# Two attention layers on one core: all engines' queues in a new order, and one wait of the exps on an earlier sum

### Which function is being tuned?

```python
def L0(x, adj):                      # 8 heads, head size 32
    q, k, v = x @ Wq + bq, x @ Wk + bk, x @ Wv + bv      # split into heads
    logits = where(adj > 0, q @ k.T / sqrt(32), -1e9)
    return relu(softmax(logits) @ v @ Wo + bo)
def L1(x, adj):
    h = x @ W.T
    e = leaky_relu(h @ a1 + (h @ a2).T, 0.2)
    return elu(softmax(where(adj == 0, -1e9, e)) @ x)
x = layernorm(x + L0(x, adj))        # x: (16, 512, 256), adj: (16, 512, 512)
x = layernorm(x + L1(x, adj))
```

### Which lines change?

No operation is added or taken away. `M_ORDER`, and the loop bodies of all five engines, get a new order of calls; the loop starts at slot -3 instead of -4, since the calls of a slot were rotated. Each queue still serves the same sixteen batches. In `weights`, the exps of a group's fourth unit (t = 3) now wait for GpSimd's sum over the second unit (which last read that probability buffer) instead of the sum over the third; the waits of the other units are the same as before. `add_keys` calls a helper `sum_keys` that emits the same instruction. The sync queue's calls stand in the same cyclic order, merely rotated.

```diff
-FIRST, LAST = -4, 20
+FIRST, LAST = -3, 20
...
         M_ORDER = (
-            ("v", 1, 0), ("av", 0, -3), ("den", 0, -1), ("f2", 0, -2), ("av", 1, -3), ("qk", 0, 1),
-            ("max", 0, 0), ("qk", 1, 1), ("v", 0, 1), ("pT", 0, -2), ("pT", 1, -2), ("den", 1, -1),
-            ("pT", 2, -2), ("pT", 3, -2), ("qk", 2, 1), ("wo", 0, -1), ("wo", 1, -1), ("max", 1, 0),
-            ("qk", 3, 1),
+            ("pT", 3, -3), ("wo", 0, -2), ("max", 1, -1), ("wo", 1, -2), ("qk", 3, 0), ("v", 1, 0),
+            ("av", 0, -3), ("den", 0, -1), ("f2", 0, -2), ("av", 1, -3), ("qk", 0, 1), ("max", 0, 0),
+            ("qk", 1, 1), ("v", 0, 1), ("pT", 0, -2), ("den", 1, -1), ("pT", 1, -2), ("qk", 2, 1),
+            ("pT", 2, -2),
         )
...
+        def added(b, u, j):
+
+            g, t = divmod(u, NT)
+            return add_done, b * ADDS + (g * 3 + t - 1) * HG + j + 1
...
# ScalarE, weights(b, u, j)
                 if b * UNITS + u > 1:
                     act.wait_ge(pv_done, b * UNITS + u - 1)
-                if t == 0:
-                    read = b * ADDS + (g * 3 - 2) * HG + j + 1
-                elif t == 1:
-                    read = b * ADDS + (g * 3 - 1) * HG + j + 1
-                else:
-                    read = b * ADDS + (g * 3 + t - 2) * HG + j + 1
-                if read > 0:
-                    act.wait_ge(add_done, read)
+                last = b * UNITS + u - 2
+                if last >= 0:
+
+                    lb, lu = divmod(last, UNITS)
+                    act.wait_ge(*added(lb, max(lu % NT, 1) + lu // NT * NT, j))
...
# GpSimd, loop body
-    add_keys(s - 2, 6, 3); add_keys(s - 2, 7, 0); add_keys(s - 2, 7, 1); add_keys(s - 2, 7, 2)
-    add_keys(s - 2, 7, 3); add_keys(s - 1, 1, 0); add_keys(s - 1, 1, 1); add_keys(s - 1, 1, 2)
-    add_keys(s - 1, 1, 3); add_keys(s - 1, 2, 0); deviation2(s - 4); add_keys(s - 1, 2, 1)
-    low_max(s - 1, 1); add_keys(s - 1, 2, 2); add_keys(s - 1, 2, 3); deviation1(s - 2)
-    add_keys(s - 1, 3, 0); add_keys(s - 1, 3, 1); add_keys(s - 1, 3, 2); add_keys(s - 1, 3, 3)
-    add_keys(s - 1, 5, 0); split_xT(s + 1); low_max(s, 0); add_keys(s - 1, 5, 1)
-    add_keys(s - 1, 5, 2); add_keys(s - 1, 5, 3); add_keys(s - 1, 6, 0); add_keys(s - 1, 6, 1)
-    add_keys(s - 1, 6, 2)
+    deviation2(s - 4); add_keys(s - 1, 2, 2); add_keys(s - 1, 2, 3); add_keys(s - 1, 3, 0)
+    add_keys(s - 1, 3, 1); deviation1(s - 2); add_keys(s - 1, 3, 2); add_keys(s - 1, 3, 3)
+    split_xT(s + 1); add_keys(s - 1, 5, 0); add_keys(s - 1, 5, 1); add_keys(s - 1, 5, 2)
+    low_max(s, 0); add_keys(s - 1, 5, 3); add_keys(s - 1, 6, 0); add_keys(s - 1, 6, 1)
+    add_keys(s - 1, 6, 2); add_keys(s - 1, 6, 3); add_keys(s - 1, 7, 0); add_keys(s - 1, 7, 1)
+    add_keys(s - 1, 7, 2); add_keys(s - 1, 7, 3); add_keys(s, 1, 0); add_keys(s, 1, 1)
+    add_keys(s, 1, 2); add_keys(s, 1, 3); add_keys(s, 2, 0); low_max(s, 1); add_keys(s, 2, 1)
...
# ScalarE, loop body
-    take_pT(s - 3, 1); take_pT(s - 3, 2); weights(s - 1, 1, 3); weights(s - 1, 2, 0)
-    take_pT(s - 3, 3); high_part(s, 2); weights(s - 1, 2, 1); high_max(s - 1, 1)
-    weights(s - 1, 2, 2); weights(s - 1, 2, 3); take_max(s - 1, 1); weights(s - 1, 3, 0)
-    weights(s - 1, 3, 1); normalise2(s - 4); high_part(s, 3); weights(s - 1, 3, 2)
-    normalise1(s - 2, 0); weights(s - 1, 3, 3); weights(s - 1, 4, 0); weights(s - 1, 4, 1)
-    weights(s - 1, 4, 2); normalise1(s - 2, 1); split_xT(s + 1); take_v(s, 1); divide(s - 3, 0)
-    weights(s - 1, 4, 3); weights(s - 1, 5, 0); negative(s - 3, 0); weights(s - 1, 5, 1)
-    leaky(s - 2, 0); leaky(s - 2, 1); leaky(s - 2, 2); weights(s - 1, 5, 2); weights(s - 1, 5, 3)
-    leaky(s - 2, 3); exp_negative(s - 3, 0); high_max(s, 0); weights(s - 1, 6, 0); divide(s - 3, 1)
-    high_part(s + 1, 0); weights(s - 1, 6, 1); graph_weights(s - 2, 0); take_max(s, 0)
-    weights(s - 1, 6, 2); weights(s - 1, 6, 3); negative(s - 3, 1); weights(s - 1, 7, 0)
-    graph_weights(s - 2, 1); weights(s - 1, 7, 1); exp_negative(s - 3, 1); weights(s - 1, 7, 2)
-    high_part(s + 1, 1); graph_weights(s - 2, 2); weights(s - 1, 7, 3); weights(s, 0, 0)
-    weights(s, 0, 1); weights(s, 0, 2); graph_weights(s - 2, 3); weights(s, 0, 3); weights(s, 1, 0)
-    take_v(s + 1, 0); take_pT(s - 2, 0); weights(s, 1, 1); weights(s, 1, 2)
+    high_part(s, 2); take_pT(s - 3, 2); weights(s - 1, 2, 1); high_max(s - 1, 1)
+    weights(s - 1, 2, 2); take_pT(s - 3, 3); weights(s - 1, 2, 3); take_max(s - 1, 1)
+    weights(s - 1, 3, 0); normalise2(s - 4); weights(s - 1, 3, 1); weights(s - 1, 3, 2)
+    high_part(s, 3); weights(s - 1, 3, 3); weights(s - 1, 4, 0); normalise1(s - 2, 0)
+    normalise1(s - 2, 1); weights(s - 1, 4, 1); weights(s - 1, 4, 2); take_v(s, 1); divide(s - 3, 0)
+    weights(s - 1, 4, 3); split_xT(s + 1); weights(s - 1, 5, 0); weights(s - 1, 5, 1)
+    leaky(s - 2, 0); weights(s - 1, 5, 2); negative(s - 3, 0); leaky(s - 2, 1); weights(s - 1, 5, 3)
+    leaky(s - 2, 2); exp_negative(s - 3, 0); leaky(s - 2, 3); weights(s - 1, 6, 0)
+    weights(s - 1, 6, 1); high_max(s, 0); weights(s - 1, 6, 2); divide(s - 3, 1)
+    high_part(s + 1, 0); negative(s - 3, 1); weights(s - 1, 6, 3); exp_negative(s - 3, 1)
+    take_max(s, 0); weights(s - 1, 7, 0); graph_weights(s - 2, 0); weights(s - 1, 7, 1)
+    graph_weights(s - 2, 1); weights(s - 1, 7, 2); graph_weights(s - 2, 2); weights(s - 1, 7, 3)
+    weights(s, 0, 0); high_part(s + 1, 1); weights(s, 0, 1); graph_weights(s - 2, 3)
+    weights(s, 0, 2); take_v(s + 1, 0); weights(s, 0, 3); weights(s, 1, 0); take_pT(s - 2, 0)
+    weights(s, 1, 1); weights(s, 1, 2); take_pT(s - 2, 1); weights(s, 1, 3); weights(s, 2, 0)
...
# VectorE, loop body
-    maximum(s, 1); residual(s - 2, 1); maximum(s, 2); moments1(s - 2, 1); maximum(s, 3)
-    maximum(s, 4); add_mask(s - 1, 3, 3); maximum(s, 5); graph_invert(s - 3); low_part(s, 3)
-    maximum(s, 6); graph_column(s - 2, 0, 0); maximum(s, 7); graph_column(s - 2, 0, 1)
-    maximum(s, 8); graph_column(s - 2, 0, 2); mask_keys(s); graph_column(s - 2, 0, 3); maximum(s, 9)
-    graph_column(s - 2, 1, 0); add_mask(s - 1, 4, 3); graph_column(s - 2, 1, 1); maximum(s, 10)
-    graph_column(s - 2, 1, 2); graph_column(s - 2, 1, 3); maximum(s, 11); maximum(s, 12)
-    turn_sums(s - 1, 0); maximum(s, 13); add_mask(s - 1, 5, 3); maximum(s, 14)
-    graph_maximum(s - 2, 0); graph_maximum(s - 2, 1); graph_maximum(s - 2, 2); maximum(s, 15)
-    graph_maximum(s - 2, 3); elu_low(s - 3, 0); maximum(s, 16); graph_shift(s - 2); elu(s - 3, 0)
-    maximum(s, 17); low_part(s + 1, 0); invert(s - 1, 0); maximum(s, 18); add_mask(s - 1, 6, 3)
-    maximum(s, 19); mask_rows(s + 1)
+    maximum(s - 1, 31); normalise(s - 2, 1)
+    if s == 0:
+        clear_rows()
+    low_part(s, 2); moments2(s - 4, 0); maximum(s, 0); moments2(s - 4, 1); add_mask(s - 1, 2, 3)
+    residual(s - 2, 0); maximum(s, 1); moments1(s - 2, 0); maximum(s, 2); maximum(s, 3)
+    residual(s - 2, 1); moments1(s - 2, 1); maximum(s, 4); add_mask(s - 1, 3, 3); maximum(s, 5)
+    maximum(s, 6); low_part(s, 3); graph_invert(s - 3); maximum(s, 7); maximum(s, 8); mask_keys(s)
+    graph_column(s - 2, 0, 0); maximum(s, 9); graph_column(s - 2, 0, 1); graph_column(s - 2, 0, 2)
+    graph_column(s - 2, 0, 3); graph_column(s - 2, 1, 0); add_mask(s - 1, 4, 3)
+    graph_column(s - 2, 1, 1); maximum(s, 10); graph_column(s - 2, 1, 2); graph_column(s - 2, 1, 3)
+    maximum(s, 11); turn_sums(s - 1, 0); maximum(s, 12); invert(s - 1, 0); maximum(s, 13)
+    graph_maximum(s - 2, 0); add_mask(s - 1, 5, 3); maximum(s, 14); graph_maximum(s - 2, 1)
+    maximum(s, 15); turn_back(s - 1, 0); graph_maximum(s - 2, 2); elu_low(s - 3, 0); maximum(s, 16)
+    graph_maximum(s - 2, 3); maximum(s, 17); add_mask(s - 1, 6, 3); graph_shift(s - 2)
+    maximum(s, 18); low_part(s + 1, 0); elu(s - 3, 0); maximum(s, 19)
     if s == 0:
         take_fold()
-    maximum(s, 20); turn_back(s - 1, 0); maximum(s, 21); add_mask(s - 1, 7, 3); maximum(s, 22)
-    low_part(s + 1, 1); maximum(s, 23); moments2(s - 3, 0); maximum(s, 24); add_mask(s, 0, 3)
-    maximum(s, 25); maximum(s, 26); normalise(s - 1, 0); elu_low(s - 3, 1); maximum(s, 27)
-    elu(s - 3, 1); maximum(s, 28); turn_sums(s - 1, 1); invert(s - 1, 1); turn_back(s - 1, 1)
-    add_mask(s, 1, 3); maximum(s, 29); normalise(s - 1, 1); mask_graph(s + 1); maximum(s, 30)
-    if s == -1:
-        clear_rows()
-    low_part(s + 1, 2); moments2(s - 3, 1); maximum(s, 31); residual(s - 1, 0); maximum(s + 1, 0)
-    moments1(s - 1, 0); add_mask(s, 2, 3)
+    maximum(s, 20); normalise(s - 1, 0); maximum(s, 21); maximum(s, 22); add_mask(s - 1, 7, 3)
+    maximum(s, 23); mask_rows(s + 1); maximum(s, 24); low_part(s + 1, 1); maximum(s, 25)
+    maximum(s, 26); add_mask(s, 0, 3); maximum(s, 27); elu_low(s - 3, 1); mask_graph(s + 1)
+    maximum(s, 28); turn_sums(s - 1, 1); elu(s - 3, 1); maximum(s, 29); invert(s - 1, 1)
+    add_mask(s, 1, 3); maximum(s, 30); turn_back(s - 1, 1)
...
# TensorE, loop body
```

(74 more changed lines are left out.)

### What does the profiler show before the change?

One profiled execution on the slowest core, in us unless ns is written; L12 is line 12 of the kernel. 1 busy time (PEld: TensorE's weight loads), 2 busy tenths in 40 slices (PEclk: granted clock), 3 DMA queues, 4 the chain that ended last, 5 costly groups with the idle time before them and its releaser, 6 DMA issues. The chain is left out here.

```text
span 951.5 us, 16583 instructions
## 1 busy us (share of the span) xinstructions
PE 886.9 (93%) x4716; PEld 562.2 (59%) x4716; DVE 842.2 (89%) x2183; ACT 610.2 (64%) x1201; POOL 623.7 (66%) x568
## 2 busy tenths in 40 slices
PE   3589999999999999999999999999999999999754
PEld 2445545666666666666666666666666665745343
DVE  5687998899999999999999999999999999988762
ACT  1135467575866677675767677675767777676754
POOL 1037858678676858678676867787675867767711
PEclk9699999999999999999999999999999999999997
DMA  6977766755556766755556776656566674601001
GB/s 148 180 146 136 156 112 112 156 88 135 104 136 119 156 134 113 140 117 125 115 131 132 146 144 112 132 117 120 121 137 134 123 167 71 142 13 46 14 31 45
DMA packets 68684, 111.97 MB, mean 118 GB/s; under 512 B 5617, under 2 KB 23282, under 8 KB 68594
## 3 DMA queue, kind: packets, MB, share of 16 engines
q1 hardware_dynamic: 68594, 110.91, 58.3%
HBM read 51.65 MB, written 8.39 MB: 63 GB/s over the span
## 5 line engine op out<-in xcount | busy, mean ns | idle before, releaser
L443 ACT ACTIVATE probs<-score_bank 128x512 f32<-128x512 f32 x512 | 298.0, 598 | 162.0 <-PE score_bank L876 85.7
L596 DVE CUSTOM_DVE_ANT_0 a_bank<-a_bank,mask_a 128x512 f32<-128x512 f32 x512 | 353.4, 692 | 38.7 <-PE a_bank L850 35.2
L325 POOL TENSOR_TENSOR psums<-psums,probs 128x512 f32<-128x512 f32 x256 | 341.3, 1360 | 3.5 <-ACT probs L443 3.4
L321 POOL TENSOR_TENSOR psums<-probs 128x512 f32<-128x512 f32 x128 | 188.8, 1500 | 166.2 <-PE m_bank L902 150.5
L876 PE MATMUL score_bank<-q_st,k_st 98*128 98x512 f32 x512 | 278.1, 545 | 2.1 <-ACT probs L443 2.1
L850 PE MATMUL a_bank<-k_st,q_st 96*128 96x512 f32 x512 | 225.7, 442 | 22.9 <-DVE maxes L596 12.0
L850 PEld LDWEIGHTS a_bank<-k_st,q_st 96*128 96x128 f32 x512 | 97.8, 191 | 104.7 <-DVE maxes L596 57.5
L875 PE MATMUL score_bank<-mask_t,ident_bf 128*128 128x512 bf16 x384 | 149.0, 388 | 2.9 <-ACT probs L443 2.6
L892 PE MATMUL o_bank<-probs,v 128*32 128x512 f32 x1024 | 136.9, 607 | 0.7 <-ACT probs L443 0.7
L950 PE MATMUL m_bank<-rows,g_pT 128*128 128x256 f32 x512 | 122.0, 383 | 0.8 <-ACT g_pT L493 0.8
L876 PEld LDWEIGHTS score_bank<-q_st,k_st 98*128 98x128 f32 x512 | 100.6, 196 | 31.1 <-issue 11.7
(11 more groups left out here) (98 smaller groups left out, 1385.4 us busy)
## 6 DMA issues: line engine op xcount, KB each, us to landing
adj_in<-in_adj SPq DMA_DIRECT2D x16, 1024.0 KB, 8.5
q_st<-q_h SPq DMA_DIRECT2D x64, 256.0 KB, 7.0
k_st<-k_h SPq DMA_DIRECT2D x64, 256.0 KB, 5.6
adj_in<-in_adjT SPq DMA_DIRECT2D x16, 1024.0 KB, 5.0
xT_in<-in_xT SPq DMA_DIRECT2D x16, 512.0 KB, 7.5
q_st<-q_l SPq DMA_DIRECT2D x32, 256.0 KB, 6.7
k_st<-k_l SPq DMA_DIRECT2D x32, 256.0 KB, 7.0
rows<-in_x SPq DMA_DIRECT2D x16, 512.0 KB, 3.9
```

Source lines behind the costliest of these rows:

```text
L321: pool.tensor_tensor(psums[:, j, :], probs[(u - 1) % 2][:, j, :], probs[u % 2][:, j, :], ALU.add).then_inc(add_done, 1)
L325: pool.tensor_tensor(psums[:, j, :], psums[:, j, :], probs[u % 2][:, j, :], ALU.add).then_inc(add_done, 1)
L443: act.activation(probs[u % 2][:, j, :], score_bank[c % 2][:], ACT.Exp, scale=SCALE).then_inc(exp_done, 1)
L596: dve.tensor_tensor_reduce(a_bank[n % 2][:], a_bank[n % 2][:], mask_a[b % 2][:, t, :], 1.0, -3.0e38, ALU.add, ALU.max, maxes[:, t, h:h + 1 ...
```

### How long did it take before?

| | kernel before |
|---|---|
| median of 3 runs | 955.16 us (954.89 to 956.88) |
| the profiled execution: its own time, its span | 953.26 us, 951.5 us |
| mean granted TensorE clock | 0.982 |
| TensorE (PE) matmuls, weight loads | 886.9 us (93%), 562.2 us (59%) |
| VectorE (DVE) | 842.2 us (89%) |
| ScalarE (ACT) | 610.2 us (64%) |
| GpSimd (POOL) | 623.7 us (66%) |

### Did it help?

Change in run time: +3.9%.

The kernel after took 991.65 us (991.01 to 995.95 in four runs) against 955.02 us of the kernel before on the same chip: a ratio of 1.0393, 95% interval 1.0359 to 1.0428. It is slower by 3.9%.

What follows compares the result with a forecast made beforehand. The prediction took TensorE to bound the steady stretch; only tighter packing of its queue counted, 955.2 - 5, given as 950.5 us, with head and tail moving by a microsecond at most; range 941 to 962 us.

Steps and rivals of the forecast that it cites:

- TensorE bounds the steady stretch of the kernel before: Steady stretch: TensorE is busy 150.00 of 150 us, VectorE 142 to 143 us, the other engines about 70%.
- The looser wait of the exps is worth nothing by itself: Exps in the 450 us stretch: at most 3.4 of 78.7 us idle can hang on GpSimd's sums; worth almost nothing alone.
- Some 20 us of packing are hidden in TensorE's queue, a quarter of it to be had: TensorE's row scores: about 46% are long, about 20 us over 800 us; the new order recovers about a quarter, 5 us.
- VectorE's durations stay as they were before: VectorE's operations, steady stretch: given no term; only the packing of TensorE's queue and the run's two ends can change.
- The way to the slower side: VectorE in an uneven rhythm, 0.4 us per batch, 961.6 us: First row scores of a batch: VectorE releases banks later, TensorE waits 6.4 us over 16 batches; slower by over 0.2%: 0.30.
- Head and tail move by a microsecond at most: Both ends of the run: same transfer cycle, merely rotated, and equally deep batch chains, so a microsecond at most.

### Why the kernel is slower, and where the prediction went wrong

The forecast was 950.5 us (941 to 962), faster by 5 us; measured were 991.65 us against 955.02, ratio 1.0393 (1.0359 to 1.0428). The main cause is a collision between two engines that no dependence ties together. In the new order GpSimd's sums of probabilities (1.4 us each on average) run while VectorE has its graph maxima, the negated maximum and an elu to do. These rose from 0.69, 0.63 and 0.68 us to 1.22 or 1.23 us on average, most of it within 14 us of a slot (a slot is one turn of the loop, one batch), and VectorE released the banks of the row scores late: TensorE waited twice per slot for 1.05 us. The slot grew by 2.49 us, from 53.90 us, which makes 30 of the 38 us of extra span; 0.4 us of the 2.49 don't show as idle time of TensorE. With GpSimd's sums cut to 32 columns, and every queue of the new order kept, the slot fell from 56.4 to 53.95 us; the old order with the same cut has 53.90 us. It isn't VectorE's load as such: 53.3 us per slot (51.2 before) would still fit into 53.9.

- **TensorE bounds the steady stretch of the kernel before.** Right: with VectorE's load cut by 2 us per slot, the slot stayed at 53.9 us.
- **The looser wait of the exps is worth nothing by itself.** Right: alone it gave 954.82 us, ratio 1.0016 (0.9984 to 1.0048).
- **Some 20 us of packing are hidden in TensorE's queue, a quarter of it to be had.** Wrong, and this step carried the forecast. It took every row score over 0.40 us for a loss that another order would save. With the sums cut to 32 columns in both, the new order has the same slot as the old, 53.95 against 53.90 us, and its mean row score takes 441 ns where it was 437 (445 ns with the full sums). (The sum has a slip of its own: 955.2 - 5 is 950.2, not 950.5.) A step-to-step difference in a timeline is no reserve until an order is seen that does without it.
- **VectorE's durations stay as they were before.** The prediction said that only the packing of TensorE's queue and the two ends could change, and so put this term at nothing without a reason; this is what failed worst. The 0.69 us of a graph maximum was its duration while GpSimd idled for 3.15 us; the same line of code takes 1.14 us in the old order once GpSimd gets two more sums in that place. With that alone the slot grew by 0.87 us, and one run took 976.08 us against 956.96 (half of it in the slots, most of the rest in one stall near the start).
- **The way to the slower side: VectorE in an uneven rhythm, 0.4 us per batch, 961.6 us.** The engine was the right one, the mechanism not: 2.5 us per batch, from longer operations, not from their rhythm. It also looked at the wrong stretch, the first row scores of a batch; the gaps came ahead of the 21st and 22nd row score of 32.
- **Head and tail move by a microsecond at most.** Wrong: 6.4 us were lost up to the first graph reciprocal (the new order also has it later in its slot; by the first row maximum of the fourth batch it is 3.0 us) and 1.8 us behind the thirteenth. The granted TensorE clock at 50 to 100 us was 0.93 instead of 1.00, being at 1.2 GHz for 6.8 us of that stretch. Up to 60 us TensorE had waited for VectorE's maxima eleven times (10.5 us) in the new order and six times (8.7 us) in the old. With GpSimd's sums cut short in both orders the first row maximum of the fourth batch came 8.2 us later in the new one (173.23 and 165.06 us), at a granted clock of 0.88 against 0.97 from 50 to 100 us. So the collisions don't explain the head; the order and the clock are left, and no run took these two apart.

The Trainium skill, in "SBUF — State Buffer", section "Who interferes with whom", says that VectorE and GpSimd share a pair of ports: an operation of VectorE with two SBUF inputs contends with a GpSimd operation that reads SBUF, one in a mode that uses both ports contends with GpSimd too, and one with at most one SBUF input outside such a mode does not. The traces agree on the first kind, 1.23 against 0.69 us, and on the row maxima, which have one SBUF input and took 0.69 us beside sums of 32 and of 512 columns. The negated maximum and the masks have one SBUF input as well and were held up (1221 against 159 ns, 1.46 against 1.22 us); no run shows in which mode they ran. The Trainium skill says there too that whoever issues first keeps the ports for its whole instruction. By that rule the wait per operation is bounded by what GpSimd is running, and the 1.13 us of the worst elu (1.81 less 0.68) lie below one sum, 1.38 us in the run of seven beside it. One wait that went over several sums is told of in the last section.

That it takes little to undo shows the cause once more: with the first elu of a slot moved behind the 26th row maximum, where GpSimd idles, and nothing else changed, the elus fell to 0.67 us, one of the two gaps went, the slot fell to 55.27 us, and the kernel took 980.57 us. Which of the others (graph maxima, shift) the remaining gap hangs on was not tried.

### What carries over to other kernels?

An order that is balanced by dependences and fixed durations isn't balanced: before moving steps of VectorE that read two SBUF tiles, or GpSimd's elementwise work, look in both timelines at what runs beside them, and keep the idle time of GpSimd where VectorE's such steps are. A spare share on average is no protection: the old order had 2 us of such waits per slot of 54 us at no cost, the new one has 4.3 us, most of them within 14 us, and TensorE waits, although VectorE's load would still fit into the old slot. How much of that lies in the amount and how much in the place, no run took apart; but two more sums in GpSimd's idle time raised VectorE's load by 0.6 us only, and the slot by 0.87 us. To tell contention from order, shrink the suspected partner (here 512 to 32 columns) and keep every queue as it is.

### What did the runs show of the hardware?

The wait isn't smaller for a small operation: the negation of four numbers per partition took 159 ns with GpSimd's sums cut to 32 columns and 1221 ns beside the full ones, 1.06 us more, and the worst elu, of 512 numbers, 1.13 us more.

GpSimd can be the one that waits. At 439.15 us of the kernel after VectorE began a mask, which took its usual 1.22 us; a sum of GpSimd that began at 439.34 us took 2.17 us instead of the usual 1.3.

A waiting operation isn't always served between two operations of GpSimd. In the old order with two added sums, a mask of VectorE that takes 1.22 us when GpSimd's sums are cut to 32 columns sat for 8.06 us beside an unbroken run of seven sums, and TensorE then waited 5.81 us for the maxima (its timelines of VectorE and TensorE, then of GpSimd, whose row merges the seven sums):

```profile
96.26 8.06 DVE L555 TENSOR_SCALAR mask_a<-adj_in 128x2048 bf16<-128x2048 int32 x1
```

```profile
105.04 0.79 PE L861 MATMUL a_bank<-k_st,q_st 96*128 96x512 f32 x1 [5.81 <-DVE maxes L607]
```

```profile
94.57 8.66 POOL L336 TENSOR_TENSOR psums<-psums,probs 128x512 f32<-128x512 f32 x7
```

The Trainium skill ("SBUF — State Buffer", the same section) has the other engine block for the whole instruction; here the mask began at 96.26 us, in the middle of the run of sums, and finished 1.09 us after the run had ended at 103.23 us, so it waited over several instructions. The measurement decides: such a wait can be a chain of instructions long. It was seen once in the 16 batches of that kernel, whose other masks of this kind took at most 1.6 us. Why this one was not served between two sums is not shown.
